# Score operands gathered by selection matmuls on the chip, and a new order of quantisation, maxima and value projection in the second layer

**Profiler page.** How to read it: one execution, slowest core, us unless ns; L and a number is a source line. 1 busy time by engine, 2 the same in 40 slices (tenths; PEclk the granted TensorE clock), 3 DMA queues, 4 the chain that set the end, 5 groups by cost and what they waited for, 6 DMA issues and landing times. The chain is left out here.

```text
span 721.1 us, 11535 instructions; the slowest of 8 cores (712.1 to 721.1 us)
## 1 busy us (share of the span) xinstructions
PE 570.5 (79%) x4397; PEld 355.6 (49%) x4397; DVE 506.6 (70%) x744; ACT 339.0 (47%) x446; POOL 295.8 (41%) x223
## 2 busy tenths in 40 slices
PE   0599889999999999945899888770690627869996
PEld 0477436777777777712455444440470314434443
DVE  5599873799987878712599788863897656867413
ACT  1543335889777767600345444452501311145772
POOL 0344272633465641016158999963348311100000
PEclk9879989999999999978899999965596677989998
DMA  8495064999999999349035554532961571010000
GB/s 238 154 280 193 2 187 119 302 298 329 315 321 317 328 322 335 125 102 265 3 113 179 160 159 154 161 127 55 318 240 39 77 82 27 1 62 2 3 2 31
DMA packets 47598, 117.66 MB, mean 163 GB/s; under 512 B 8219, under 2 KB 11931, under 8 KB 43152
## 3 DMA queue, kind: packets, MB, share of 16 engines
q1 hardware_dynamic: 38576, 91.21, 41.6%
q0 software_dynamic: 8960, 25.63, 11.7%
HBM read 99.56 MB, written 20.48 MB: 166 GB/s over the span
## 5 line engine op out<-in xcount | busy, mean ns | idle before, releaser
L661 POOL DMA_INDIRECT ex_xg<-rows_scratch,m_tokens x64 | 97.5, 1524 | 100.6 <-PE bank L812 78.5
L751 DVE SCALAR_TENSOR_TENSOR ex_wl<-m_ex_stage,ex_wh 128x2048 f16<-128x2048 f32 x32 | 73.5, 2296 | 20.6 <-ACT ex_wh L682 12.1
L62 PE MATMUL bank<-ex_xT,ex_wh 128*128 128x256 f16 x256 | 69.8, 273 | 0.0
L63 PE MATMUL bank<-ex_xT,ex_wl 128*128 128x256 f16 x256 | 69.8, 273 | 0.0
L61 PE MATMUL bank<-ex_xT,ex_wh 128*128 128x256 f16 x256 | 69.8, 273 | 0.0
L996 POOL DMA_INDIRECT la_parts<-y_scratch,m_slots x48 | 60.0, 1249 | 14.0 <-issue 13.3
L682 ACT ACTIVATE ex_wh<-m_ex_stage 128x2048 f16<-128x2048 f32 x32 | 60.9, 1902 | 4.1 <-PEq L230 4.1
L1658 DVE TENSOR_REDUCE m_mx<-bank 128x1 f32<-128x512 f32 (+2 forms) x96 | 48.1, 551 | 16.7 <-PE bank L1760 13.4
L61 PE MATMUL bank<-m_la_parts,m_xhl 128*128 128x512 f16 x96 | 38.4, 400 | 17.3 <-POOL la_v L1025 10.0
L1635 ACT ACTIVATE m_stage<-bank 128x1024 f32<-128x1024 f32 (+3 forms) x64 | 40.9, 649 | 22.1 <-PE bank L1779 14.8
L61 PE MATMUL bank<-ex_wh,ex_hh 128*128 128x512 f16 x128 | 48.5, 379 | 0.0
(11 more groups left out here) (285 smaller groups left out, 1543.5 us busy)
## 6 DMA issues: line engine op xcount, KB each, us to landing
m_ex_stage<-in_WE SPq DMA_DIRECT2D x34, 1024.0 KB
y_scratch<-ex_y SPq DMA_DIRECT2D x32, 512.0 KB
m_x<-in_x SPq DMA_DIRECT2D x16, 256.0 KB, 3.9
la_side<-in_w1T SPq DMA_DIRECT2D x8, 512.0 KB, 6.2
la_side<-in_w2T SPq DMA_DIRECT2D x8, 512.0 KB, 6.3
m_stage<-in_w1T SPq DMA_DIRECT2D x4, 1024.0 KB, 13.7
m_stage<-in_w2T SPq DMA_DIRECT2D x4, 1024.0 KB, 15.0
rows_scratch<-ln_xt SPq DMA_DIRECT2D x8, 256.0 KB, 2.2
```

The source lines that it names most:

```text
L62: pe.matmul(out, w_hi, x_lo, start=False, stop=False, **kw)
L63: return pe.matmul(out, w_lo, x_hi, start=False, stop=stop, **kw)
L661: pool.indirect_dma_start(xg[:, t % XR, :], None, m.rows_dram, bass.IndirectOffsetOnAxis(ap=m.tokens[:, at:at + 1], axis=0), **bound).then ...
L751: dve.scalar_tensor_tensor(wl[:, i % WR, :], stage[:, i % SR, :], WS, wh[:, i % WR, :], ALU.mult, ALU.subtract).then_inc(w_lo, 1)
```

**Starting point.**

| | us |
|---|---|
| measured time, median of 3 runs (lowest, highest) | 727.41 (726.23, 727.45) |
| the profiled execution's own time | 722.92 |
| its span, slowest core (all cores: 712.1 to 721.1) | 721.1 |

**Reference program.**

```python
xn = _layernorm(x, axis=-1)
# attention: 32 query heads, 8 key/value heads, head size 16, causal
q = rope(x @ wq.T); k = rope(x @ wk.T); v = x @ wv.T
scores = einsum('bhtd,bhsd->bhts', q, repeat(k, 4)) / sqrt(16) + causal mask
s = (softmax(scores) @ repeat(v, 4)) @ wo.T
# feed-forward with ternary weights, 2048 wide
def absmean_quant(w):
    scale = mean(abs(w))
    return sign(w) * (abs(w) >= 0.7 * scale)
h = gelu(xn @ absmean_quant(w1).T + b1, approximate=False)
g = silu(h @ absmean_quant(w2).T + b2)
x = x + s * g
```

**Change tried.**

- The clearing of semaphores and the barrier ahead of the second layer norm are gone; past semaphores are cleared by GpSimd at the start of the linear attention.
- q and k no longer pass through DRAM. Key weights are loaded a second time with their two halves swapped, so that one rotation gives all 128 rows; the halves stay in `half`, and matmuls with 0/1 matrices (`picks`, loaded from DRAM) put their rows in the places of the stacked operands. Two key heads share one operand of 128 rows (`ks` has 4 pairs); `qs` holds zeros in the other head's 64 rows and is stored in the order that the maxima use, so the sorting copy is gone too. ScalarE and VectorE copy the picked banks out.
- GpSimd turns the second weight matrix into a ternary one in 16 pieces of 128x512, three operations each, 8 pieces in `project_qkv` and 8 between steps of the feed-forward. VectorE does the first matrix: one piece in `project_qkv`, three in steps 0, 3 and 7. The float32 pieces go through a ring of four buffers.
- The values are projected in steps 2 and 5 of the feed-forward; the first 48 maxima are spread from step 1 to step 13.
- The layer norm's `xn` lies in the space of `qs`.

```diff
     k, w = divmod(n, 2)
-    sp.dma_start(m.stage[w][:, k], m.ternary[w * PIECES + k]).then_inc(m.staged[n], 16)
+    if n >= STAGE_RING:
...
-        xn = sb("xn", [P, NJ, D])
+        xn = sb("xn", [P, NJ, D]) if first else m.qs.rearrange("p g r h q -> p (g r h q)").bitcast(F32).rearrange(
+            "p (j d) -> p j d", d=D)
...
-                sp.dma_start(m.sin1[:, :], m.d["sin1"]).then_inc(m.angles_loaded, 16)
-
-                for n in range(STAGED_FIRST):
+                for table, name in ((m.cos1, "cos1"), (m.sin1, "sin1"), (m.cosq, "cosq"), (m.sinq, "sinq"),
+                                    (m.k_units, "k_units")):
+                    sp.dma_start(table[:, :], m.d[name]).then_inc(m.angles_loaded, 16)
+                load_ternary(sp, m, 0)
+                sp.dma_start(m.picks[:, :, :], m.d["picks"]).then_inc(m.picks_loaded, 16)
+                for n in range(1, STAGE_RING):
                     load_ternary(sp, m, n)
...
-def quantise(dve, m, n):
-
-
-    k, w = divmod(n, 2)
-    to = m.w2[:, k * DC:(k + 1) * DC, :] if w else m.w1[:, :, k * D:(k + 1) * D]
-    weight = m.stage[w][:, k]
-    dve.wait_ge(m.staged[n], 16)
-    dve.tensor_scalar(to, weight, m.thr[:, 1, w:w + 1], None, ALU.is_le).then_inc(m.below, 1)
-    dve.wait_ge(m.below, n + 1)
-    dve.scalar_tensor_tensor(to, weight, m.thr[:, 0, w:w + 1], to, ALU.is_ge, ALU.subtract).then_inc(m.quantised, 1)
+def quantise(dve, m, k):
+
+
+    to = m.w1[:, :, k * D:(k + 1) * D]
+    weight = m.stage[:, 2 * k % STAGE_RING]
+    dve.wait_ge(m.staged[2 * k], 16)
+    dve.tensor_scalar(to, weight, m.thr[:, 1, 0:1], None, ALU.is_le).then_inc(m.below[0], 1)
+    dve.wait_ge(m.below[0], k + 1)
+    dve.scalar_tensor_tensor(to, weight, m.thr[:, 0, 0:1], to, ALU.is_ge, ALU.subtract).then_inc(m.up_quantised, 1)
+
+
+def quantise_down(pool, m, n):
+
+
+    k, c = divmod(n, DC)
+    to = m.w2[:, n, :]
+    weight = m.stage[:, (2 * k + 1) % STAGE_RING, c]
+    above = m.above[:, n % 2, :]
+    pool.wait_ge(m.staged[2 * k + 1], 16)
+    pool.tensor_scalar(to, weight, m.thr[:, 1, 1:2], None, ALU.is_le)
+    pool.tensor_scalar(above, weight, m.thr[:, 0, 1:2], None, ALU.is_ge).then_inc(m.below[1], 1)
+    pool.wait_ge(m.below[1], n + 1)
+    ins = pool.tensor_tensor(to, above, to, ALU.subtract)
+    ins.then_inc(m.down_quantised, 1)
...
+        def free_after(engine, n):
+
+            if n >= RING:
+                last = n - RING
+                if last < KP:
+                    engine.wait_ge(k_kept, last + 1)
+                else:
+                    for i in range(2):
+                        engine.wait_ge(q_kept[i], last - KP + 1)
+
+        def k_kept_at(n):
+
+            u, pair = divmod(n, PAIRS)
+            return m.ks[:, pair, u * TT:(u + 1) * TT]
+
+        def q_kept_at(n, b):
+
+            u, rest = divmod(n, QB)
+            pair, s = divmod(rest, 2)
+            g = 2 * (2 * u + pair) + b
+            return m.qs[b * ROWS:(b + 1) * ROWS, g, :, 2 * s:2 * s + 2, :].rearrange("p r h q -> p h r q")
+
+        def q_picked(n, b):
+            return m.bank[b * ROWS:(b + 1) * ROWS, (KP + n) % RING, :].rearrange("p (h r q) -> p h r q", h=2, q=QT)
 
...
         @block.scalar
         def _(act):
             for c in range(DC):
                 act.wait_ge(m.wqkv_loaded[c], 16)
                 act.activation(w_hi[:, c, :], m.wqkv[:, c, :], ACT.Copy, scale=WS).then_inc(w_high, 1)
+            act.activation(m.xqh[:, :, :].rearrange("p c (k s) -> p c k s", s=OWN), own(m.xh), ACT.Copy).then_inc(own_copied, 1)
+            act.activation(m.xql[:, :, :].rearrange("p c (k s) -> p c k s", s=OWN), own(m.xl), ACT.Copy).then_inc(own_copied, 1)
             for n in range(UN):
-                rows, cols = size(n)
                 act.wait_ge(turned, n + 1)
-                if n >= 2:
-                    act.wait_ge(stored[n % 2], n // 2 * 16)
-                act.activation(pr[0:rows, n % 2, 0, :, 0:cols], ev[0:rows, n % 2, :, 0:cols], ACT.Copy).then_inc(hi_done, 1)
-            for i in range(2):
-                act.wait_ge(v_mm, i + 1)
-                act.activation(m.vg[:, 4 * i:4 * i + 4, :, 0:HD],
-                               m.bank[:, 6 + i, :].rearrange("p (j h e) -> p j h e", j=4, e=HD), ACT.Copy,
-                               scale=1.0 / (XS * WS))
+                act.activation(half[:, n, 0, :], rot[:, n % 2, :], ACT.Copy).then_inc(hi_done, 1)
+            for n in range(KP):
+                act.wait_ge(picked, n + 1)
+                act.activation(k_kept_at(n), m.bank[:, n % RING, :], ACT.Identity, bias=m.k_units[:, 0:1]).then_inc(k_kept, 1)
+            act.wait_ge(zeroed, 2)
+            for n in range(2 * QB):
+                act.wait_ge(picked, KP + n + 1)
+                act.activation(q_kept_at(n, 0), q_picked(n, 0), ACT.Copy).then_inc(q_kept[0], 1)
...
+                if n < K_UNITS:
+                    tok = slice(n * TT, (n + 1) * TT)
+                    dve.tensor_tensor(x1[:, b, :], m.bank[:, 2 * n, :], m.cos1[:, tok], ALU.mult)
+                    dve.tensor_tensor(x2[:, b, :], m.bank[:, 2 * n + 1, :], m.sin1[:, tok], ALU.mult).then_inc(mults, 1)
+                    dve.wait_ge(mults, n + 1)
+                    dve.tensor_tensor(rot[:, b, :], x1[:, b, :], x2[:, b, :], ALU.add).then_inc(turned, 1)
+                else:
+                    at = m.bank[:, 2 + n, :].rearrange("p (a t) -> p a t", a=2)
+                    two = lambda x: x[:, b, :].rearrange("p (a t) -> p a t", a=2)
+                    every = lambda x: x[:, :].unsqueeze(1).broadcast_to([P, 2, QN])
+                    dve.tensor_tensor(two(x1), at, every(m.cosq), ALU.mult)
+                    dve.tensor_tensor(two(x2), at, every(m.sinq), ALU.mult).then_inc(mults, 1)
+                    dve.wait_ge(mults, n + 1)
+                    dve.wait_ge(lo_done, n - 1)
+                    dve.tensor_tensor(two(rot)[:, 0], two(x1)[:, 0], two(x2)[:, 1], ALU.subtract)
+                    dve.tensor_tensor(two(rot)[:, 1], two(x1)[:, 1], two(x2)[:, 0], ALU.add).then_inc(turned, 1)
+
+            def low(n):
+                dve.wait_ge(hi_done, n + 1)
+                dve.tensor_tensor(half[:, n, 1, :], rot[:, n % 2, :], half[:, n, 0, :], ALU.subtract).then_inc(lo_done, 1)
...
+            q = m.qs[:, :, :, :, :].rearrange("p (g b) r h q -> p b g (r h q)", b=2)
+            for b in range(2):
+                pool.memset(q[(1 - b) * ROWS:(2 - b) * ROWS, b], 0.0).then_inc(zeroed, 1)
+            pool.wait_ge(zeroed, 2)
+            for n in range(2 * DC):
+                quantise_down(pool, m, n)
...
+            def project(bank, at, w, xs, first=False):
+                for c in range(DC):
+                    if first:
+                        pe.wait_ge(w_low, c + 1)
+                    ws = slice(w, w + P)
+                    mm = split_product(pe, m.bank[:, bank, at], w_hi[:, c, ws], w_lo[:, c, ws], xs[0][:, c], xs[1][:, c],
+                                       c == 0, c == DC - 1)
+                return mm
+
+            def pick_k(n):
+                u, pair = divmod(n, PAIRS)
+                pe.wait_ge(lo_done, u + 1)
+                free_after(pe, n)
+                for a in range(2):
+                    mm = pe.matmul(m.bank[:, n % RING, :], m.picks[:, 2 * pair + a, :], half[:, u, a, :],
+                                   start=(a == 0), stop=(a == 1))
+                mm.then_inc(picked, 1)
+
+            def pick_q(n):
+                u, rest = divmod(n, QB)
+                pair, s = divmod(rest, 2)
+                pe.wait_ge(lo_done, K_UNITS + u + 1)
+                free_after(pe, KP + n)
                 for i in range(2):
-                    for c in range(DC):
-                        if n == 0 and i == 0:
-                            pe.wait_ge(w_low, c + 1)
-                        ws = slice(at + i * rows, at + (i + 1) * rows)
-                        xs = (m.xh, m.xl) if kind == "k" else (m.xqh, m.xql)
-                        x_hi, x_lo = (x[:, c, u * TT:(u + 1) * TT] if kind == "k" else x[:, c, :] for x in xs)
-                        mm = split_product(pe, m.bank[0:rows, 2 * (n % 2) + i, 0:cols], w_hi[:, c, ws], w_lo[:, c, ws],
-                                           x_hi, x_lo, c == 0, c == DC - 1)
+                    at = 2 * PAIRS + 4 * (pair * REP + 2 * s + i)
+                    for a in range(2):
+                        for odd in range(2):
+                            mm = pe.matmul(m.bank[:, (KP + n) % RING, i * QN:(i + 1) * QN], m.picks[:, at + 2 * a + odd, :],
+                                           half[:, K_UNITS + u, a, odd * QN:(odd + 1) * QN],
+                                           start=(a == 0 and odd == 0), stop=(a == 1 and odd == 1))
+                mm.then_inc(picked, 1)
+
+            for n in range(K_UNITS):
+                tok = slice(n * TT, (n + 1) * TT)
+                xs = (m.xh[:, :, tok], m.xl[:, :, tok])
+                for i in range(2):
```

(214 more changed lines are left out.)

49 lines of the change are left out of this document (11 added, 38 removed).

**After the run.** The kernel now needs 0.92% more time.

The changed kernel takes 733.4 us (median; 732.48 to 735.23) against 727.41 us before, ratio 1.0092, 95% interval 1.0072 to 1.0112: slower by 6 us. The profiled execution has a span of 731.5 us on its slowest core, core 0, and 717.7 to 731.5 us over all.

What follows compares the result with a forecast made beforehand. The second layer was taken to run one engine at a time, with 44 us of idle time removed but only partly returned: 5 + 12 + 4 = 21 us, from 727.4 to 706 us, between 697 and 717.

Steps and rivals of the forecast that it cites:

- The barrier gives 5 us.: Ahead of the second layer norm: GpSimd's 5.68 us wait for clearing and barrier goes, giving 5 us.
- The projection block ends 12 us earlier.: Second layer's projections: block ends near 548 us instead of 561, about 12 saved, 10 of them values projection moved away.
- 4 us net gain in the feed-forward; GpSimd's pieces delay some steps.: Feed-forward: 16 us stall goes, values add 10, GpSimd's 8 pieces of 4 us delay some low halves; 4 us net.
- A stall of 16 us gone: Inside the feed-forward: TensorE's 16.0 us standstill until the last strided load of score operands landed was to go.
- values of 10 us: Values projection moved into the feed-forward: 96 matmuls at about 0.11 us each, 10 us.
- The way to the other side: GpSimd's comparisons at two to three times its subtraction, doubled by VectorE: block 15 us later, 737 us; slower had chance 0.05.
- Both idle times of TensorE: TensorE's 22.4 us gap behind the projections was to shrink, its 16.0 us stall in the feed-forward to go.
- the rest behind the feed-forward: Weighted sums and output projection behind the feed-forward: same work as before, no gain in the sum.

**Why the prediction was wrong.**

The forecast was 706 us, 21 us faster; the change measured 733.4 against 727.4 us, 6 us slower. The main cause is that GpSimd makes the second weight matrix ternary. With that work alone given back to VectorE and all else of the change kept, the kernel took 703.4 us against 724.99 us for the kernel before on the same chip. The changed kernel as it stood is 0.9% slower than the kernel before, this one 2.8% faster (interval 2.4 to 3.2%), some 20 us.

- **"The barrier gives 5 us."** It gave 2.4. GpSimd's idle time ahead of the second layer norm went from 5.68 to 3.27 us on each of the eight cores. The step put the whole wait down to what the change removes; the wait at the end of the block before remained. This was read from the two traces; the barrier alone was not put back.
- **"The projection block ends 12 us earlier."** The stretch from the start of the norm to the feed-forward shortened by 0.6 us. That GpSimd would end the block was said; its work was put too low. The prediction priced 24 operations at 1.33 us at most, 32 us, and its end at 548 us leaves 5 us for the two fills, which it did not price; 37 us in all. The fills took 7.06 us and the 24 operations 38.9 us from 523.4 to 562.3, 46 us in all, and they began at 516.2 us instead of 511. The bound was taken from a two-operand subtraction, but a comparison with a threshold took 1.57 us alone and up to 2.70 us in this block beside VectorE. With GpSimd relieved of the second matrix here too, this stretch took 53.9 us, 8.9 less than with only the feed-forward's half taken from it.
- **"4 us net gain in the feed-forward; GpSimd's pieces delay some steps."** This is the step that turned the sign: the feed-forward became 11.0 us longer. A stall of 16 us gone and values of 10 us come in leave 6; a net gain of 4 put the delay by GpSimd's eight pieces, together with VectorE's work, at 2 us. Two things were missed. First, the transfer of the third of four large pieces of the second matrix stands behind sixteen small copies in SyncE's queue, which took 11.52 us to issue; GpSimd waited 14.2 us for it with the low half of step 1 behind it, and TensorE stood still for 17.0 us. With the transfers issued first the feed-forward was 6.4 us shorter and the kernel took 726.6 us against 724.99 for the kernel before. Second, eight pieces of about 4.3 us (1.57 + 1.57 + 1.15) and the low halves of 0.67 us share one queue over eleven steps: GpSimd was busy for 46.66 of 53 us, and TensorE waited for low halves for 23.7 us of the feed-forward, 14.1 with the transfers issued first. With VectorE doing this half that wait was 1.9 us, the feed-forward took 69.3 us instead of 88.2 and the kernel 709.4 us. The values were priced too high: their 96 matmuls took two stretches of 2.8 us, 0.058 us each instead of 0.11, so 5.6 us instead of 10.
- **The way to the other side** was named as GpSimd's pieces, at two to three times the subtraction's price, for 737 us. The place was right, the condition was not: against the 1.33 us that was taken for the subtraction, a comparison cost 1.57 us alone, 1.2 times as much, and 1.83 us in the mean of all 32 (30.1 + 28.4 us), 1.4 times. It needed no such price, because the wait for the late piece and the shared queue did the rest. A chance of 0.05 was too low for a sum whose feed-forward term held no account of GpSimd's busy time per step.
- **What held.** Both idle times of TensorE shrank or went (22.4 to 11.2 us, 16.0 to 0), and the rest behind the feed-forward stayed (78.1 and 78.3 us). With all of the second matrix made ternary by VectorE the gain was some 20 us, near the 21 forecast, but that is luck in the sum and another kernel than the one forecast: by stages it is 2.4 us ahead of the norm, 9.9 in the norm and the projection block, 7.1 in the feed-forward and 2.0 behind it, where 5, 12, 4 and 0 were forecast.

With GpSimd relieved the part behind the feed-forward was also 2 us shorter (76.1 against 78.3 us). Nothing was run to find out why.

**What to carry to other kernels.**

When an engine gets work between the steps of a loop and also makes something that each step needs, add up all it does per step and compare that with the step, before asking whether the engine was idle: GpSimd was busy for 12.46 of 77 us of this feed-forward before and for 51.18 of 89 after, all but 4.5 of these in one stretch of 53. Look also at what stands ahead of the work's input in the queue that issues transfers; here sixteen small copies, needed only at the very end, took 11.52 us to issue and held back the piece behind them by as much. And price an operation by a row of the same operation on the same engine, or by a wide range if there is none.

**What the runs showed of the hardware.**

- GpSimd's comparison of 128x512 float32 with a threshold per partition, one tensor in, took 1.57 us alone, longer than its subtraction of two 128x512 float16 tensors (1.15 us) and than its sums over float32 tensors of that size (1.26 us). VectorE did the comparison over 128x2048, four times as much, in 1.28 us. One whole piece cost VectorE 1.28 + 2.47 = 3.75 us and GpSimd 4 x 4.3 = 17 us. The Trainium skill, GPSIMD Engine Reference, section 4.1 Engine selection, calls one-input operations of GpSimd roughly line-rate; these rows do not agree, and they decide. Its section 3.1 has about 2.6 cycles per element for two inputs, which at the 1.2 GHz it uses gives an estimate of 1.1 us for 512; the 1.15 us here agrees.
- The two engines slow each other. GpSimd's comparison took 3.60 us when VectorE worked on its own piece, and 1.56 us right after it; VectorE's comparison over 128x2048 took 1.96 us beside GpSimd, and 1.28 us in the feed-forward in which GpSimd had only low halves to make (changed kernel, timeline of 613 to 620 us):

```profile
613.35 1.96 DVE L1352 TENSOR_SCALAR m_w<-m_stage,m_thr 128x2048 f16<-128x2048 f32 x1
...
615.34 2.63 DVE L1354 SCALAR_TENSOR_TENSOR m_w<-m_stage,m_thr,m_w 128x2048 f16<-128x2048 f32 x1
615.82 3.60 POOL L1365 TENSOR_SCALAR m_w<-m_stage,m_thr 128x512 f16<-128x512 f32 x1
...
619.39 1.56 POOL L1366 TENSOR_SCALAR m_above<-m_stage,m_thr 128x512 f16<-128x512 f32 x1
```

  VectorE's second operation there, `SCALAR_TENSOR_TENSOR`, reads two SBUF tensors. That agrees with the Trainium skill, GPSIMD Engine Reference, section 8 Key points, by which GpSimd shares its SBUF interfaces with VectorE and contends with VectorE's instructions that have two SBUF inputs.
- The issue of sixteen 32 KB copies within SBUF took SyncE 11.52 us, 0.72 us each, and held back the transfer behind them.
